# One program block for the slot loop, the dense stage and the experts, with dense work placed in the loop's last half iteration and the last expert in two halves of tokens

### What does this kernel compute?

```python
slots = layernorm(x)
for _ in range(3):                                   # the loop
    q = rmsnorm(slots) @ Wq.T
    attn = softmax(q @ k_proj.T * SCALE, axis=-2)
    attn = attn / (attn.sum(-1) + 1e-6)
    slots = gru_cell(attn @ v_proj, slots, ...)
x = x + tanh(g_xattn) * slots                        # x1
h = layernorm(x)                                     # dense stage
scores = sigmoid(h @ gate_w.T)
topk_score, topk_ids = top_k(scores.T, 512)
shared = (silu(h @ sh_gate.T) * (h @ sh_up.T)) @ sh_down.T
xin = h[topk_ids]                                    # experts
eo = (silu(xin @ gw.T + gb) * (xin @ up_w.T + up_b)) @ down_w.T + down_b
out = zeros.at[topk_ids].add(eo * topk_score)
x = x + tanh(g_ffn) * (out + shared)
```

### Which lines change?

The loop, the dense stage and the experts become one block, with tiles at fixed places in SBUF and shared PSUM banks (`wide`, `down`, `side`). The second half of the last iteration, which has no softmax, gets the dense stage's first work between its GRU units. ScalarE takes `tanh_g * slots` out of PSUM and GpSimd adds `x` for five groups; VectorE does both in one operation for the other three. The first expert's weights are split into high and low during the end of the dense stage. The last expert runs in two halves of 256 tokens, with its bias, scale and two scatters at the end of each half.

```diff
-        with ExitStack() as loop:
...
-            block = loop.enter_context(nc.Block())
...
+            block = main.enter_context(nc.Block())
...
+                turn_slots(0, (v_attn, 2 * PAIRS * ITERS))
+                turn_slots(1)
+                gru_unit(LAST, 1, 0, 0)
+                turn_slots(2, (a_xs, 1))
+                turn_slots(3, (a_xs, 2))
+                gru_unit(LAST, 1, 0, 1)
+                gru_unit(LAST, 1, 1, 0)
+                gru_unit(LAST, 1, 1, 1)
+                turn_slots(4, (a_xs, 3))
+                gru_unit(LAST, 1, 2, 0)
+                turn_h(0, (a_xs, 4))
+                gru_unit(LAST, 1, 2, 1)
+                turn_slots(5, (v_x1, 1))
+                turn_h(1, (a_hf, 1))
+                gru_unit(LAST, 1, 3, 0)
+                turn_h(2, (a_hf, 2))
+                gru_unit(LAST, 1, 3, 1, lambda: turn_slots(6, (v_x1, 2)))
+                turn_h(3, (a_xs, 5))
...
+                into_hidden(0, 0, 0)
...
+                router(0)
+                router(1)
+                turn_slots(7, (a_h, RUN_UNITS + 1), (v_pre, RUN_UNITS + 1))
+                router(2)
+                turn_h(4, (a_hf, 4))
+                router(3)
+                turn_h(5, (v_x1, 3))
+                router(4)
+                router(5)
+                turn_h(6, (a_hf, 5))
+                turn_h(7, (a_hf, 6))
+                router(6)
+                router(7).then_inc(m_log, 1)
...
+                def first_x1(*groups):
+                    for g in groups:
+                        if g in VEC_X:
+                            add_x(g)
+                        statistics(g)
...
+                gru_group(LAST, 1, 0, (lambda: first_x1(0, 1),), (lambda: first_x1(2, 3),))
+                gru_group(LAST, 1, 1, (lambda: chain(0),), (lambda: chain(1),))
+                gru_group(LAST, 1, 2, (lambda: first_x1(4),), (lambda: first_x1(5),))
+                gru_group(LAST, 1, 3, (lambda: chain(2),))
+                first_x1(6)
+                first_x1(7)
+                chain(3)
...
+                        hidden(n, f + LAG)
+                        if g == G - 2:
+                            act.wait_ge(m_u, (G - 2) * FS)
+                            split(0, f)
...
+                for m in range(2 * FE):
+                    into_last(E - 1, m)
+                    if m >= LAG:
+                        out_of_last(E - 1, m - LAG)
+                for m in range(2 * FE - LAG, 2 * FE):
+                    out_of_last(E - 1, m)
```

More of the change, by code:

```diff
@@ new lines, in flamingo_kernel, with ps @@
+    WCOL = 6 * P
+    FS = w_shared.shape[1]
+    FE = w_expert.shape[2]
+    HALF_F = FE // 2
+    LAG = 2
+    G_BIS = G // 2
+    ROW = D + E
+    BIG = 8192.0
+    HALF_T = T // 2
+    AW, BW = 32, 16
+    NW = BLK * G
+    HALVES = 2
+    HW = NW // HALVES
+    HC = HW * E
+    RING = 4
+    AHEAD = 5
+    assert G * E == P and CAP == AW * BW and 2 * FS * G_BIS >= 30 and E % BLK == 0 and FS == BLK == 4
+    with ExitStack() as whole:
+        def ps(name, shape, dt=F32):
+            return whole.enter_context(nc.psum_tensor(name, shape, dt))
@@ L89, in flamingo_kernel @@
[L89 to L103, removed]
@@ L179, in flamingo_kernel @@
[L179 to L190, removed]
@@ L191, in flamingo_kernel @@
[L191 to L194, removed]
+            first = Region(O + 154624, O + 212096)
+            xs = first("xs", [P, NT, D])
+            ctx_sb = first("ctx_sb", [P, M // P, D])
+            ctx_sq = first("ctx_sq", [P, M // P, D])
+            wq_sb = first("wq_sb", [P, KC, D])
+            wk_sb = first("wk_sb", [P, KC, D])
+            wv_sb = first("wv_sb", [P, KC, D])
@@ new lines, in _ @@
+                load_x(7)
+                store_h(4)
+                sp.wait_ge(v_new, ITERS * G + 1)
+                sp.dma_start(raw[:, 0:HALF_F, :], w_expert[0, :, 0:HALF_F, :]).then_inc(l_w[0], 16)
+                sp.dma_start(b_gate[:, :, :], gate_b).then_inc(l_b, 16)
+                sp.dma_start(b_up[:, :, :], up_b).then_inc(l_b, 16)
+                for g in range(5, G):
+                    store_h(g)
+                sp.wait_ge(a_score, 1)
+                srows = rows[:, D:ROW].rearrange("(g c p) e -> c p g e", c=BLK, p=P)
@@ new lines, in _, with store_y @@
+                for c in range(BLK):
+                    sp.dma_start(srows[c], score_t[:, c * P:(c + 1) * P].rearrange("p (g e) -> p g e", e=E))\
+                        .then_inc(w_score, 16)
+                def store_y(g):
+                    sp.wait_ge(p_y, g + 1)
+                    sp.dma_start(out[bass.ds(g * GROUP, GROUP), :].rearrange("(b p) d -> p b d", p=P),
+                                 y[:, :, :]).then_inc(w_y, 16)
+                with sp.Fori(0, G - 2) as g:
+                    store_y(g)
@@ new lines, in _ @@
+                sp.dma_start(b_down[:, :, :], down_b.rearrange("(a e) d -> a e d", a=1).to_broadcast([P, E, D]))\
+                    .then_inc(l_b, 16)
+                store_y(G - 2)
+                store_y(G - 1)
+                sp.wait_ge(w_score, 16 * BLK)
+                for i in range(2):
+                    sp.wait_ge(w_rows[i], 16 * G // 2)
+                with sp.Fori(0, E - 1) as e:
+                    for h in range(2):
+                        sp.wait_ge(a_w, e * FE + (h + 1) * HALF_F)
+                        sp.wait_ge(v_w, e * FE + (h + 1) * HALF_F)
+                        sp.dma_start(raw[:, half_slice(h), :],
+                                     w_expert[bass.ds(e + 1, 1), :, half_slice(h), :].rearrange("a p f n -> p (a f) n"))\
+                            .then_inc(l_w[h], 16)
@@ L682, in _, with turn_slots @@
                 half_iteration(ITERS - 1, 0, True, False)
-                half_iteration(ITERS - 1, 1, False, False)
+                def turn_slots(g, *free):
+                    pe.wait_ge(v_new, LAST * G + g + 2)
+                    for wait in free:
+                        pe.wait_ge(*wait)
+                    for b in range(BLK):
+                        for k in range(KC):
+                            c0 = g * GROUP + b * P
+                            last = nc.tensor.transpose(slot_banks(g)[:, k, b * P:(b + 1) * P], slots[:, k, c0:c0 + P],
+                                                       ident[:, :])
+                    last.then_inc(t_tok, 1)
@@ new lines, in turn_h @@
+                def turn_h(g, *free):
+                    if g < G - 1:
+                        pe.wait_ge(a_norm, g + 1)
+                    else:
+                        pe.wait_ge(v_norm, 1)
+                    for wait in free:
+                        pe.wait_ge(*wait)
+                    for b in range(BLK):
+                        for k in range(KC):
+                            last = nc.tensor.transpose(h_banks(g)[:, k, b * P:(b + 1) * P], hg[:, g % 2, b, k * P:(k + 1) * P],
+                                                       ident[:, :])
+                    last.then_inc(t_h, 1)
@@ new lines, in router @@
+                def router(g):
+                    pe.wait_ge(*h_low_done(g))
+                    sl = group_of(g)
+                    c0 = P - E - g * E
+                    n = 0
+                    for k in range(KC):
+                        for w, h in ((gw_hi, slots_hi), (gw_hi, slots_lo), (gw_lo, slots_hi)):
+                            n += 1
+                            last = nc.tensor.matmul(logit[:, :], w[:, k, c0:c0 + P], h[:, k, sl],
+                                                    start=(g == 0 and n == 1), stop=(g == G - 1 and n == 3 * KC))
+                    return last
@@ new lines, in into_hidden @@
+                def into_hidden(n, g, f, between=None):
+                    sl = bass.ds(g * GROUP, GROUP)
+                    for bank, s_m, s_v, c in ((gate_bank(f), m_g, a_silu, 0), (up_bank(f), m_u, v_hid, 2)):
+                        pe.wait_ge(s_v, n + 1)
+                        m = 0
+                        for k in range(KC):
+                            if c == 2 and k == 1 and between is not None:
+                                between()
+                            cols = slice((c + k) * P, (c + k + 1) * P)
+                            for w, h in ((sh_hi, slots_hi), (sh_hi, slots_lo), (sh_lo, slots_hi)):
+                                m += 1
+                                last = nc.tensor.matmul(bank, w[:, f, cols], h[:, k, sl],
+                                                        start=(m == 1), stop=(m == 3 * KC))
+                        last.then_inc(s_m, 1)
@@ new lines, in out_of_hidden @@
+                def out_of_hidden(n, g, f, low=None):
+                    pe.wait_ge(*((p_lo, n + 3) if low is None else low))
+                    if f == 0:
+                        pe.wait_ge(a_y, g + 1)
+                    for b in range(BLK):
+                        tok = slice(b * P, (b + 1) * P)
+                        for m, (h, w) in enumerate(((hid_hi, sh_hi), (hid_lo, sh_hi), (hid_hi, sh_lo))):
```

(171 more changed lines are left out.)

1424 lines of the change are left out of this document (627 added, 797 removed).

### What does the profiler show before the change?

One profiled execution on the slowest core, in us unless ns is written; L12 is line 12 of the kernel. 1 busy time (PEld: TensorE's weight loads), 2 busy tenths in 40 slices (PEclk: granted clock), 3 DMA queues, 4 the chain that ended last, 5 costly groups with the idle time before them and its releaser, 6 DMA issues. The chain is left out here.

```text
span 1232.5 us, 18143 instructions
## 1 busy us (share of the span) xinstructions
PE 1123.5 (91%) x6078; PEld 961.2 (78%) x6078; DVE 825.6 (67%) x1552; ACT 552.1 (45%) x812; POOL 421.1 (34%) x327
## 2 busy tenths in 40 slices
PE   5559999999999745999997999999999999999995
PEld 4448888888888644888786888888888888888884
DVE  7575868777766588587874666666666666666662
ACT  4243554454544354323235444545554444545541
POOL 5232434444300034243442123443334323433332
PEclk9659999999999877999998999999999999999998
DMA  4310001010101063110117344434443444434421
GB/s 154 94 35 1 20 15 35 0 34 0 34 1 35 20 215 102 48 34 17 35 26 245 106 129 137 131 94 124 131 136 94 122 129 137 132 95 123 130 35 18
DMA packets 47523, 98.72 MB, mean 80 GB/s; under 512 B 11392, under 2 KB 37248, under 8 KB 43136
## 3 DMA queue, kind: packets, MB, share of 16 engines
q1 hardware_dynamic: 33728, 79.13, 19.7%
q0 software_dynamic: 12288, 17.31, 8.3%
q10 hardware_dynamic: 1472, 1.84, 0.4%
HBM read 74.11 MB, written 17.07 MB: 74 GB/s over the span
## 5 line engine op out<-in xcount | busy, mean ns | idle before, releaser
L1945 DVE SCALAR_TENSOR_TENSOR ehid<-eup,b_up,esilu 128x512 f32<-128x512 f32 x128 | 96.1, 751 | 180.0 <-PE eup L1814 167.6
L1782 POOL DMA_INDIRECT out_tokens<-yo,idx_out x64 | 114.9, 1795 | 240.4 <-DVE yo L1919 225.8
L1868 ACT ACTIVATE esilu<-egate,b_gate 128x512 f32<-128x512 f32 x128 | 87.7, 685 | 156.2 <-PE egate L1814 156.2
L1827 PE MATMUL edown<-w_hi,eh_hi 128*128 128x256 f32 x512 | 145.3, 284 | 0.0
L1827 PE MATMUL edown<-w_hi,eh_lo 128*128 128x256 f32 x512 | 144.3, 282 | 0.0
L1827 PE MATMUL edown<-w_lo,eh_hi 128*128 128x256 f32 x512 | 143.0, 279 | 0.0
L1877 ACT ACTIVATE eh_hi<-ehid 128x512 fp32r<-128x512 f32 x128 | 81.0, 633 | 114.2 <-DVE ehid L1945 114.2
L1897 DVE TENSOR_TENSOR w_lo<-raw,w_hi 128x768 fp32r<-128x768 f32 x128 | 121.2, 949 | 2.1 <-ACT w_hi L1857 2.1
L541 PE MATMUL gate_banks<-slots_hi,whh_hi 128*128 128x512 f32 x288 | 116.6, 405 | 0.0
L541 PE MATMUL gate_banks<-slots_lo,whh_hi 128*128 128x512 f32 x288 | 114.2, 397 | 0.0
L541 PE MATMUL gate_banks<-slots_hi,whh_lo 128*128 128x512 f32 x288 | 112.9, 392 | 0.0
(11 more groups left out here) (300 smaller groups left out, 2637.5 us busy)
## 6 DMA issues: line engine op xcount, KB each, us to landing
raw<-in_w_expert SPq DMA_DIRECT2D x32, 1536.0 KB, 6.8
token_rows<-work SPq DMA_DIRECT2D x8, 512.0 KB, 3.9
out_tokens<-y SPq DMA_DIRECT2D x8, 512.0 KB, 2.9
attn<-rms_c SPq DMA_DIRECT2D x24, 128.0 KB, 2.3
attn<-expo SPq DMA_DIRECT2D x24, 128.0 KB, 2.4
work<-in_x SPq DMA_DIRECT2D x4, 512.0 KB, 6.0
raw<-in_x SPq DMA_DIRECT2D x4, 512.0 KB, 6.8
b_down<-in_down_b SPq DMA_DIRECT2D x1, 2048.0 KB, 9.6
```

What stands on the lines that cost most here:

```text
L1782: pool.indirect_dma_start(out, bass.IndirectOffsetOnAxis(idx_out[:, j:j + 1], 0), yo[:, j, :], None, compute_op=ALU.add).then_inc(g_add, 16)
L1827: last = nc.tensor.matmul(edown[:, j // 2, (j % 2) * D:(j % 2 + 1) * D], h[:, f % RING, tok], w[:, f, 4 * P:6 * P], start=(f == 0 and m == ...
L1868: nc.scalar.activation(esilu[:, f % 2, :], egate[:, f % 2, :], ACT.Silu, bias=b_gate[:, bass.ds(e, 1), f:f + 1].rearrange("p a b -> p (a b ...
L1945: nc.vector.scalar_tensor_tensor(ehid[:, f % 2, :], eup[:, f % 2, :], b_up[:, bass.ds(e, 1), f:f + 1].rearrange("p a b -> p (a b)"), esilu ...
```

### How long did it take before?

| what | value |
|---|---|
| median of 3 runs | 1233.95 us (1233.3 to 1234.78) |
| the profiled execution | 1234.22 us, span 1232.5 us |
| PE busy | 1123.5 us, 91% of the span |
| DVE busy | 825.6 us, 67% |
| ACT busy | 552.1 us, 45% |
| POOL busy | 421.1 us, 34% |
| mean granted clock of PE | 0.953 of full speed |

### What was expected?

TensorE was taken to bound the kernel nearly everywhere except where the change acts, where VectorE becomes the limit. Savings of 29 us (transition), 4 (hand-over) and 3 (end) summed to 36 us, so 1198 us, range 1187 to 1211 us.

### What happened to the run time?

Run time went down by 2.4%.

The changed kernel takes 1204.32 us in the median of 4 runs (1202.21 to 1206.33), the kernel before 1233.62 us; the ratio is 0.9763 (95% interval 0.9741 to 0.9785), a gain of 29.3 us. The profiled execution took 1202.21 us, the fastest of the four, with a span of 1200.5 us against 1232.5 us.

A forecast was written before the change was run, and what follows sets the result against it.

The forecast's parts named there:

- the main mechanism: Last half iteration: turns and routers, about 25 us at full clock, run beside some 45 us of GRU matmuls.
- The term of 29 us for the transition: Last half iteration to routers: half iteration ends near 450 us, last router near 470 us, about 29 us saved.
- the last tail: Behind the last group: turn, add, statistics, chain, turn, split and router stay serial, about 20 us.
- Each chain of small VectorE steps: Between the two GRU units of a group: four chains of about 7 us, first step alone 1.27 us.
- The term of 4 us for the hand-over to the experts: Dense stage to experts: two waits go, gathered rows land around 655 us and still need splitting; about 4 us saved.
- The term of 3 us for the end: Behind the last product: two scatters instead of four give 3.7 us, less half a microsecond for shorter matmuls.

### Why was the prediction right or wrong?

The forecast was 1198 us with a range of 1187 to 1211; 1204.3 us came out. The direction and the main mechanism were right, but two of the three terms of its sum were too large, one of them with the wrong sign, and a fourth was missing.

**The main cause** of the measured gain is that the dense stage's first work (turning, adding `x`, normalising, splitting) now runs beside the GRU units of the last half iteration, as forecast. With that work put back behind the units, and everything else left as changed, the kernel took 1219.4 us instead of 1204.3: 15.1 of the 29.3 us. TensorE then waited 20.7 us for the first normalised group, a wait that the overlap fills with GRU matmuls. From the start of the half iteration to the work behind the routers TensorE's idle time was 33.4 us in that run and 18.0 in the changed kernel, its busy time 80.9 and 80.7.

**The term of 29 us for the transition was too large.** From the start of the half iteration to the work behind the routers the kernel before took 123.3 us and the changed one 98.7: 24.7 us gained, about 16 by overlap. The other 9, which the run with the work put back also gained, are put down to the single block and its order, as the 6.6 us of waiting at the block's end are gone; of them no run took a part away. The forecast followed VectorE through the GRU operations and the added work: the half iteration would take 73.5 us from 376.5, the last tail 20 more, and the last router end near 470 us. (Those times give 30 us, of which it wrote 29.) The tail was right: 20.1 us from VectorE's last GRU operation (452.5 us) to the work behind the routers (472.6). This term failed in the half iteration, which took 78.6 us, from 373.9. Two errors in it pulled against each other. Each chain of small VectorE steps from statistics to reciprocal root was put at about 7 us. In the kernel before the four took 3.3, 7.5, 10.7 and 9.1 us, in the changed one 3.5, 3.3, 5.3 and 7.5. The forecast's 1.27 us for the chain's first step was the mean of two steps of 0.17 us and two of 2.37: two were held up by GpSimd, and the mean hid it. Two of the four in the kernel before, and the GpSimd operation beside the second, from the timelines of DVE and POOL:

```profile
440.07 0.17 DVE L41 TENSOR_SCALAR rtmp<-var 128x8 int32<-128x8 int32 x1
...
461.92 2.37 DVE L41 TENSOR_SCALAR rtmp<-var 128x8 int32<-128x8 int32 x1
...
461.88 2.39 POOL L1212 TENSOR_TENSOR slots_lo<-silu,slots_hi 128x1024 fp32r<-128x1024 f32 x1 [4.50 <-ACT slots_hi L1428]
```

And the forecast charged the GRU's operations nothing for that hold-up in the new place. In the changed kernel ten VectorE operations grew by some 17 us in all, 11 of them the GRU's (each one's duration less its usual one: 2.79 less 0.69, 2.75 less 1.22, and so on). When four of GpSimd's subtractions there were replaced by fills, the GRU's operations beside them went from 2.3 to 2.8 us back to 0.7 to 1.2 us, and the kernel to 1198.8 us, 5.5 us faster. In that run's trace the stretch took 94.1 us instead of 98.7: about what the term had lost. It is not the whole account, for VectorE also stood idle there for 5.8 us until GpSimd had added `x`, which had first to be loaded, and no run took this away.

The Trainium skill, "SBUF — State Buffer", section "SBUF: two separate sides", says that VectorE and GpSimd share one port pair as an exclusive lock: of a VectorE operation with two SBUF inputs and a GpSimd operation that reads SBUF, the one that starts first blocks the other. The trace agrees: the GRU's `pre` from two SBUF tiles took 2.79 us beside GpSimd's addition of `x`, which had started 0.1 us before it; the operation right behind it, with one input in PSUM, took 0.69 us beside the next addition; the statistics with one input kept their 1.41 us for four; and beside fills, which read nothing, the GRU's `dif` took 1.23 us. Two inputs are not the whole condition, for the chain's first step, held up for 2.37 us above, has only `var` as its input.

**The term of 4 us for the hand-over to the experts failed in its sign.** The forecast was that the block's end (5.7 us) and the wait for split weights (2.7 us) would go, and that the gathered rows, landing as before, would leave some 6 of the 10.3 us. The two waits did go, but others of 6.6 us (for the gathered rows) and 3.1 us (for their low part, which VectorE splits off) stand in their place, and the hand-over grew to 11.7 us. The 2 MB load of `b_down`, the experts' bias, which used to follow the gather, is now issued just ahead of the gather and of the last two stores of `y`. The store of `y` that holds back the last scaling landed 13.8 us after its issue. With only this load issued earlier, the wait for the rows fell to 3.6 us, the hand-over to 8.0 us, and the kernel took 1198.7 us. That is still 1.7 us more than forecast, and for these no run shows the cause. The step that failed is the landing of the gather, taken from the kernel before without asking which transfers had been moved beside it.

**The term of 3 us for the end was right in kind.** Two scatters instead of four follow the last product: that stretch went from 14.1 to 10.1 us. With the divided last expert alone the kernel before took 1231.5 us against 1233.0, a gain of 1.5 us and not 3. The experts' own time grew by 1.1 us in it, 0.5 in the matmuls, as charged, and 0.6 in waiting; the rest of the shortfall is open.

**A term was missing.** The single block puts all tiles at fixed places, and TensorE's matmuls of 512 columns follow each other faster: in the experts every 0.228 us instead of every 0.233, in the loop every 0.228 instead of every 0.2305, in all four kernels with that placement. With only the experts' rows and weights moved to their new SBUF places, the kernel before took 1229.75 us instead of 1234.19; with only the PSUM banks moved, 1234.28. So of the 29.3 us about 4 come from this in the experts, which grew only 3.0 us shorter since the divided last expert takes 1.1 back. That the 3 us gained before the last half iteration have the same cause is likely but was not tried; two kernels with the same placement there, the changed one and the one with the work put back, differ by 1.5 us.

The forecast missed by 6 us, then. In the profiled executions it lost 4.3 us in the transition, 5.4 at the hand-over and 1.3 in the rest of the dense stage, for which no run shows the cause, and won some 7 us that it had not counted on, 3.0 before the last half iteration and 3.5 in the experts above all; the other 2 us are that the profiled executions lie 32.0 us apart and the medians 29.3. That the range held it owes something to terms that cancelled, which is luck.

### What carries over to other kernels?

Where a serial chain of small steps keeps the strongest engine idle, lay it beside that engine's work of the stage before: 15 us here. Before counting on it, look at the durations one by one and not at a group's mean, and ask of every operation that lands beside new neighbours who shares its port or its queue: a GRU operation that GpSimd held up took 2.79 us instead of 0.69, and a load moved ahead of a gather cost 3.0 of the 6.6 us that TensorE then waited. When tiles move, compare the distance between the starts of equal matmuls before and after, over the whole kernel.

### What did the runs show of the hardware that was not expected?

The distance between matmuls of equal shape, at the full granted clock and with no wait between them, depended on where their operands lie in SBUF: 0.2328 to 0.2329 us in the three kernels with the old places in the experts, 0.2298 us with the rows and weights moved, 0.2284 us in the four kernels with the whole new placement. PSUM banks made no difference (0.2328 us). Which address matters, of the rows or the weights, stays open.

GpSimd loses in the same meetings: its four subtractions took 10.12 us beside the GRU's operations in the changed kernel, where the dense work put behind the units let them run in 7.08 us, by POOL's timeline of that run:

```profile
435.71 7.08 POOL L860 TENSOR_TENSOR sh_lo<-sh_full,sh_hi 128x768 fp32r<-128x768 f32 x4
```
